# One opening with its gates on 128 partitions, and two matmul orders, in a gated delta rule block with mixture of experts

## The diff under test

The gates are laid out as 128 partitions (4 blocks of tokens by 32 heads) by 512 tokens: four groups of products write four row ranges of one bank each for b and a, and ScalarE, VectorE and TensorE work on tiles of 512 or 1,024 elements. The opening goes by quarters of the tokens: the square root and reciprocal become Ln and Exp, and statistics, normalising and transposing of the quarters are interleaved over the engines. The projections, taps and sums of item 0 for q and k, its gate load and its masks are done inside the opening, among the gates' steps, and the stream starts at the third filling slot. Clearing xacc and ssA and the update of nw1 go from VectorE to GpSimd. The clearing of a memory buffer (xd_dram) is still issued by SyncE, now ahead of the stream. In every slot, TensorE's first z tile comes ahead of the output projection of the item before, and the eight sums of squares are split: those for q stand behind the second z tile, those for k stay last. Cut to its core:

```diff
-        gy = ABf[0:NV, 0:2 * T]
-        gt = ABf[0:NV, 2 * T:4 * T]
-        gG = ABf[0:NV, 4 * T:5 * T]
-        gones = ABf[0:NV, 5 * T:5 * T + S]
+        G0 = 12 * 6 * P
+        gy = ABf[:, G0:G0 + 1024]
+        gt = ABf[:, G0 + 1024:G0 + 2048]
+        gG = ABf[:, G0 + 2048:G0 + 2560]
+        gones = ABf[:, G0 + 2560:G0 + 2560 + S]
...
-            for s in range(4):
+            for s in range(2, 4):
...
-                    if isinstance(it.n, int) and (it.n, it.s) == (-1, 1):
-                        sp.wait_ge(s_pool0, 2)
-                        sp.dma_start(xd_dram[0:T, :].rearrange("(p r) d -> p (r d)", p=P),
-                                     X[:, :, :].rearrange("p u i -> p (u i)")).then_inc(s_zero, 16)
-                        sp.wait_ge(s_gdve, 1)
-                        sp.dma_start(g_dram.rearrange("b h t -> h b t"), gG.rearrange("p (b t) -> p b t", b=NB))\
-                            .then_inc(s_gd, 16)
-                        sp.wait_ge(s_zero, 16)
-                        sp.wait_ge(s_gd, 16)
...
+                weights_kq(0)
+                for g in range(4):
+                    sp.dma_start(dta[g * NV:(g + 1) * NV, 0:1], dt_bias).then_inc(s_consts, 16)
+                    sp.dma_start(dta[g * NV:(g + 1) * NV, 1:2], A_log).then_inc(s_consts, 16)
+                sp.dma_start(nw1[:, :, :], norm_w).then_inc(s_consts, 16)
+                weights_v(0)
+                sp.wait_ge(s_gdve, 1)
+                for g in range(4):
+                    sp.dma_start(g_dram[2 * g:2 * g + 2].rearrange("b h t -> h b t"),
+                                 gG[g * NV:(g + 1) * NV, :].rearrange("p (b t) -> p b t", b=2)).then_inc(s_gd, 16)
+                sp.wait_ge(s_xn, NT)
+                sp.wait_ge(s_gd, 64)
+                sp.dma_start(GB[:, 0, :, :].rearrange("p (b v) t -> p b (v t)", b=2),
+                             g_dram[0:2, 0:2, :].rearrange("b v t -> b (v t)").partition_broadcast(P))\
+                    .then_inc(g_in[0].sem, 16)
+                sp.wait_ge(s_pool0, 2)
+                sp.dma_start(xd_dram[0:T, :].rearrange("(p r) d -> p (r d)", p=P),
+                             X[:, :, :].rearrange("p u i -> p (u i)")).then_inc(s_zero, 16)
+                sp.wait_ge(s_zero, 16)
+                sp.sem_inc(sp_seen, 1)
...
+                def gate_products(blk):
+                    pe.wait_ge(s_xte, 2 * blk + 2)
+                    pe.wait_ge(s_xlo, 2 * blk + 2)
+                    pe.wait_ge(s_split, 2)
+                    w = wz[:, :, 0:KC * 64].rearrange("p e (a c) -> p e a c", a=KC)
+                    for half in range(2):
+                        ins = split_product(bank[6 + half][blk * NV:(blk + 1) * NV, :], w,
+                                            slice(NV - NV * half, 2 * NV - NV * half), blk)
                     ins.then_inc(s_ba, 1)
-                pe.wait_ge(s_gdve, 1)
-                for t in range(NT):
-                    ins = nc.tensor.transpose(bank[6][:, t * NV:(t + 1) * NV], gy[:, T + t * P:T + (t + 1) * P],
-                                              ident[0:NV, 0:NV])
-                ins.then_inc(s_gt, 1)
-                pe.wait_ge(s_gact, 8)
-                pe.wait_ge(s_pool0, 2)
-                pe.wait_ge(s_tg, 1)
+
+                def gate_transposes():
+                    pe.wait_ge(s_gdve, 1)
+                    pe.wait_ge(s_gact, 2)
+                    for i in range(4):
+                        ins = nc.tensor.transpose(bank[6][:, i * P:(i + 1) * P], gy[:, 512 + i * P:512 + (i + 1) * P],
+                                                  ident[:, :])
+                    ins.then_inc(s_gt, 1)
...
-                def kq_sums(it, z_before):
-                    if not it.live:
-                        return
-                    wait(pe, kq_sq, it, 2)
+                def q_sums(it, z_before):
+                    if not it.live:
+                        return
+                    wait(pe, kq_sq, it, 1)
+                    wait(pe, kq_cv, it, 2)
                     if z_before.live:
                         wait(pe, z_ev, z_before, 1)
-                    for ct, sq in ((0, junk[:, :]), (1, cbuf[:, 0, :, :].rearrange("p b t -> p (b t)"))):
-                        for i in range(4):
-                            ins = mm(bank[0][:, 4 * ct + i:4 * ct + i + 1], sq[:, i * P:(i + 1) * P], onesc[:, :],
-                                     start=True, stop=True)
+                    for i in range(4):
+                        mm(bank[0][:, i:i + 1], junk[:, i * P:(i + 1) * P], onesc[:, :], start=True, stop=True)
+
+                def k_sums(it):
+                    if not it.live:
+                        return
+                    wait(pe, kq_sq, it, 2)
+                    for i in range(4):
+                        ins = mm(bank[0][:, 4 + i:5 + i], cbuf[:, 0, i // 2, (i % 2) * P:(i % 2 + 1) * P], onesc[:, :],
+                                 start=True, stop=True)
                     ins.then_inc(kq_ss.sem, 1)
...
                     phase5(it, 0)
                     phase1(it, 1)
+                    z_tile(it, 0)
                     project_out(before, 1)
-                    z_tile(it, 0)
                     phase6(it, 0)
                     phase2(it, 1)
                     v_transpose(i1, 1)
                     z_tile(it, 1)
+                    q_sums(i3, it)
                     phase7(it, 0)
                     phase3(it, 1)
-                    kq_sums(i3, it)
+                    k_sums(i3)
+
+
+                first = Item(0, 0)
+                pe.wait_ge(s_pool0, 1)
+                transpose_group(0)
+                transpose_group(1)
+                gate_products(0)
+                transpose_group(2)
+                gate_products(1)
+                kq_tile(first, 0)
+                transpose_group(3)
+                gate_products(2)
+                gate_products(3)
+                kq_tile(first, 1)
+                gate_transposes()
+                pe.wait_ge(s_pool0, 2)
+                q_sums(first, Item(-1, 1))
+                k_sums(first)
+                pe.wait_ge(s_tg, 1)
                 run_stream(slot)
...
             def _(act):
                 a = nc.scalar.activation
-                act.wait_ge(s_st, NT)
-                act.wait_ge(s_pool0, 2)
-                a(rstd[:, :], mv[:, :, 1], ACT.Sqrt, bias=epsb[:, 0:1]).then_inc(s_sq, 1)
-                for g in range(8):
-                    act.wait_ge(s_xt, g + 1)
-                    t4, kc = g // 2, g % 2
-                    a(xnT[:, 0, kc, t4 * 512:(t4 + 1) * 512], bank[2 + g % 4][:, :], ACT.Copy).then_inc(s_xte, 1)
-                act.wait_ge(s_consts, 48)
-                for i in range(8):
-                    half, blk = i // 4, i % 4
-                    act.wait_ge(s_ba, i + 1)
-                    o = gy[:, half * T + blk * 512:half * T + (blk + 1) * 512]
-                    if half == 0:
-                        a(o, bank[i % 2][0:NV, :], ACT.Identity, bias=dta[:, 0:1],
-                          scale=1.0 / W_SCALE).then_inc(s_gact, 1)
-                    else:
-                        a(o, bank[i % 2][0:NV, :], ACT.Copy, scale=-1.0 / W_SCALE).then_inc(s_gact, 1)
-                act.wait_ge(s_gact, 8)
-                nc.scalar.preload_act_table_set(EXP_SET)
-                a(gt, gy, ACT.Abs).then_inc(s_gact, 1)
-                act.wait_ge(s_gact, 9)
-                a(gt, gt, ACT.Exp, scale=-1.0).then_inc(s_gact, 1)
-                a(negA[:, :], dta[:, 1:2], ACT.Exp).then_inc(s_gact, 1)
-                act.wait_ge(s_gact, 11)
-                a(gt, gt, ACT.Ln, bias=1.0).then_inc(s_gact, 1)
-                act.wait_ge(s_gt, 1)
-                a(TG[:, :, :].rearrange("p t h -> p (t h)"), bank[6][:, :], ACT.Copy).then_inc(s_tg, 1)
+                def ln_scale(g):
+                    s4 = slice(4 * g, 4 * g + 4)
+                    act.wait_ge(s_st, 4 * g + 4)
+                    a(rstd[:, s4], mv[:, s4, 1], ACT.Ln, bias=epsb[:, 0:1]).then_inc(s_rl, 1)
+                    act.wait_ge(s_rl, g + 1)
+                    a(rstd[:, s4], rstd[:, s4], ACT.Exp, scale=-0.5).then_inc(s_sq, 1)
+
+                def take_xt(t4):
+                    for kc in range(KC):
+                        g = 2 * t4 + kc
+                        act.wait_ge(s_xt, g + 1)
+                        a(xnT[:, 0, kc, t4 * 512:(t4 + 1) * 512], bank[2 + g % 4][:, :], ACT.Copy).then_inc(s_xte, 1)
+
+                def gate_logs():
+                    act.wait_ge(s_ba, 4)
+                    act.wait_ge(s_consts, 144)
+                    a(gy[:, 0:512], bank[6][:, :], ACT.Identity, bias=dta[:, 0:1], scale=1.0 / W_SCALE).then_inc(s_gact, 1)
+                    a(gy[:, 512:1024], bank[7][:, :], ACT.Copy, scale=-1.0 / W_SCALE).then_inc(s_gact, 1)
+                    act.wait_ge(s_gact, 2)
+                    a(gt, gy, ACT.Abs).then_inc(s_gact, 1)
+                    act.wait_ge(s_gact, 3)
```

(195 more changed lines are left out.)

## The computation

```python
B, S, D, NK, NV = 8, 256, 256, 16, 32            # heads of 128
h = layernorm(x)
q, k, v, z = split(h @ W_qkvz.T);  b, a = split(h @ W_ba.T)      # b, a: one number per token and value head
q, k, v = split(silu(causal_conv4(concat(q, k, v))))
beta, g = sigmoid(b), -exp(A_log) * softplus(a + dt_bias)         # the gates
q, k = l2norm(q), l2norm(k)                       # sums of squares over 128
for t in range(S):                                # per head, in blocks of 128 in the kernel
    state = state * exp(g[t])
    state = state + outer(k[t], beta[t] * (v[t] - k[t] @ state))
    o[t] = q[t] @ state
x = x + (rmsnorm(o) * (1 + norm_w) * silu(z)) @ W_out.T
x = x + moe(layernorm(x))                         # 8 experts, top 1, and a shared one
```

## Where the time went without the edit

| | |
|---|---|
| median of 3 runs | 2371.64 us (2369.39 to 2379.78) |
| profiled execution, its own time | 2371.66 us |
| its span | 2369.9 us |
| PE, DVE, ACT, POOL busy | 2148.0 (91%), 1405.1 (59%), 1378.8 (58%), 1293.5 us (55%) |
| mean granted TensorE clock | 0.912 |
| PE busy in 0 to 40 us, 40 to 60 us, 60 to 90 us | 16.49, 0.00, 10.70 us |
| load of one item's gate rows (GB<-g_rows), issue to landing | 4.8 us |

### Its profile

The page is one execution under the profiler, slowest core; times in us unless marked ns, Lnnn a source line. Parts: engine busy times, 40 slices in busy tenths (PEclk is TensorE's granted clock), DMA queues, the critical chain, the costliest instruction groups (busy, mean ns, idle before and its releaser), DMA issues. The chain is left out here.

```text
span 2369.9 us, 43348 instructions
## 1 busy us (share of the span) xinstructions
PE 2148.0 (91%) x13764; PEld 1631.6 (69%) x13764; DVE 1405.1 (59%) x2557; ACT 1378.8 (58%) x3307; POOL 1293.5 (55%) x4298
## 2 busy tenths in 40 slices
PE   2569999999999999999999999999999999995894
PEld 1247777777777777777777777777777777774473
DVE  5346666666666666666666666666666666654211
ACT  3356666666666666666666666666666666642121
POOL 1175666566565665666655665666666666640202
PEclk8679999999999999999999999999999999997997
DMA  1222222222222222222222222222222222113124
GB/s 41 87 62 47 55 57 52 55 57 59 57 52 59 57 48 58 53 63 53 56 54 56 49 52 58 59 50 59 57 54 57 50 61 55 46 21 109 54 86 130
DMA packets 267378, 138.86 MB, mean 59 GB/s; under 512 B 214832, under 2 KB 233232, under 8 KB 267024
## 3 DMA queue, kind: packets, MB, share of 16 engines
q1 hardware_dynamic: 239760, 64.79, 12.4%
q10 hardware_dynamic: 25856, 67.11, 10.1%
q0 software_dynamic: 1536, 4.20, 0.6%
HBM read 110.62 MB, written 25.43 MB: 57 GB/s over the span
## 5 line engine op out<-in xcount | busy, mean ns | idle before, releaser
L1225 POOL TENSOR_TENSOR tmpL<-AL,XL 128x60 f32<-128x60 f32 (+24 forms) x1984 | 556.4, 280 | 587.8 <-DMA AL<-a_blocks 437.3
L1229 POOL TENSOR_TENSOR XL<-XL,tmpL 128x60 f32<-128x60 f32 (+24 forms) x1984 | 574.8, 290 | 155.3
L1024 DVE SCALAR_TENSOR_TENSOR cbuf<-bank,ckq,cbuf 128x510 f32<-128x510 f32 (+2 forms) x384 | 286.7, 747 | 98.1 <-ACT cbuf L773 88.8
L1024 DVE SCALAR_TENSOR_TENSOR cbuf<-bank,cv,cbuf 128x510 f32<-128x510 f32 (+2 forms) x384 | 286.1, 745 | 18.8 <-ACT cbuf L800 8.1
L1108 DVE STREAM_TRANSPOSE X<-Y 32x256 f32<-32x256 f32 x192 | 83.3, 434 | 336.7 <-DMA Y<-x_blocks 332.6
L614 PE MATMUL bank<-wo,zs 128*128 128x256 f32 x1024 | 245.7, 383 | 1.1 <-DVE zs L1081 0.9
L1019 DVE TENSOR_TENSOR AB<-E,bank 128x1024 f32<-128x1024 f32 (+1 forms) x256 | 231.7, 946 | 5.9 <-PE bank L511 3.6
L773 ACT ACTIVATE cbuf<-bank,ckq 128x512 f32<-128x512 f32 x128 | 87.8, 686 | 240.2 <-PE bank L415 228.3
L415 PE MATMUL bank<-xnT,wkq 128*128 128x512 f16 x768 | 191.1, 386 | 15.4 <-DVE cbuf L1024 13.4
L614 PEld LDWEIGHTS bank<-wo,zs 128*128 128x128 f32 x1024 | 184.8, 190 | 21.3 <-issue 1.5
L415 PE MATMUL bank<-xnT,wz 128*128 128x512 f16 (+1 forms) x816 | 197.2, 379 | 1.7 <-issue 1.7
(11 more groups left out here) (183 smaller groups left out, 4403.8 us busy)
## 6 DMA issues: line engine op xcount, KB each, us to landing
GB<-g_rows ACTq DMA_DIRECT2D x64, 512.0 KB, 4.8
AL<-a_blocks ACTq DMA_DIRECT2D x64, 512.0 KB
a_blocks<-AB SPq DMA_DIRECT2D x256, 32.0 KB, 1.7
x_blocks<-XL SPq DMA_DIRECT2D x64, 128.0 KB, 5.8
Y<-x_blocks SPq DMA_DIRECT2D x256, 32.0 KB, 2.1
AB<-in_W SPq DMA_DIRECT2D x12, 352.0 KB, 3.9
wst<-in_Wkq SPq DMA_DIRECT2D x16, 256.0 KB, 2.6
wst<-in_Wv SPq DMA_DIRECT2D x16, 256.0 KB, 2.5
```

What stands on the lines that cost most here:

```text
L1024: ins = v_.scalar_tensor_tensor(out=c, in0=ps[:, :, 0:S - d], scalar=taps[:, 3 - d:4 - d], in1=c, op0=ALU.mult, op1=ALU.add)
L1225: g_.tensor_tensor(t, a_blk[:, j, j + 1:BLK].unsqueeze(1).to_broadcast([P, k, m]), XL[:, r, 0:k, j].unsqueeze(2).to_broadcast([P, k, m]), ...
L1229: ins = g_.tensor_tensor(o, o, t, ALU.subtract)
```

## Forecast, written ahead of the run

The prediction took TensorE to work nearly without a gap in the stream and the serial chain through the gates to bound the opening. It took 36 us off there and 0 in the stream: 2371.6 - 36 = 2336 us, range 2320 to 2352 us.

## On the chip

Run time went down by 3.2%.

The changed kernel takes 2299.3 us (median of 4 runs, 2287.7 to 2301.7), the kernel before 2372.0 us (median of 4). The ratio is 0.968, 95% interval 0.964 to 0.972: 3.2% or 72.7 us faster. The profiled execution took 2301.72 us, its span is 2300.0 us.

A forecast was written before the change was run, and what follows sets the result against it.

The forecast's parts named there:

- the chain through the gates: In the opening: every engine stands behind this serial chain; shortening it was to start the stream 36 us earlier.
- The ScalarE passes: In the opening's gates: three long passes (abs, exp, log), estimated at 1.0 us each instead of 3.6 us.
- the store, the load and the masks: In the opening, behind the gates: gate store, load of item 0's gate rows and masks, some 10 us.
- The stream's third filling slot: At the end of the opening: it could go on at 52 to 56 us instead of 90.10 us.
- The clearing of the memory buffer: Ahead of the stream: it might hold the first block store by a few microseconds.
- the steady stream: The slots after the opening: same work in another order, so no gain or loss counted there.
- the wait at the slot's end: TensorE's wait for VectorE's transposes of the inverses, 1.63 us: left alone, 0 give or take 10 us over 64 slots.
- The way to the other side: In each slot: earlier q sums delay ScalarE's evictions and next decays, 0.8 us in each of 64 slots, giving 2387 us.

## Review

### Why the prediction was wrong

**The main cause.** The change took off 72.7 us (2372.0 to 2299.3 us) through two parts: with the old order in the slots the new opening took off 31.9 us, and with the old opening the new order in the slots took off 41.2 us. The prediction had the first and missed the second. The order acts through TensorE's clock. With the eight sums of squares together at the end of a slot, 2.0 us of one-column products stood right in front of the next slot, and at the start of 51 of 61 slots the clock was down from 2.4 to 1.2 GHz (counted by a pair of products there that takes 1.02 us at the one and 1.90 us at the other). With the q sums moved behind the second z tile it was down in 30. The changed kernel with only the sums put back together took 2324.6 us, with 51 fallen slots, and with only the z tile put back it took 2288.4 us, with 23, so the split is the cause and not the earlier z tile. Four extra one-column products per slot took 2347.6 us at the slot's end and 2303.5 us in its middle, so the place of such products makes the difference, not their number. Nor do longer waits explain it: among the slots that TensorE began without a wait, the clock had fallen in 50 of 70 in the three kernels with the sums together and in 0 of 74 in the four with one group of four, the k sums, at the end. That it matters that these products are one column wide, and not only that some group stands there, is argued and not shown: no kernel put wide products in that place.

**The opening was right in its path and near in size.** The prediction said that the chain through the gates sets when the stream starts, and that the change takes 36 us off it. The first full slot starts at 108.26 instead of 141.76 us, 33.5 us earlier, and the kernel with the opening alone measured 31.9 us. The ScalarE passes were put at 1.0 us and took 1.06. The gates were put to end near 43 us, and their transposes start at 47.57, 4.6 us later; the store, the load and the masks behind them were put at some 10 us and took 10.2, up to the first decays at 57.81 us. The stream's third filling slot was put at 52 to 56 us. Its first product does start at 53.28 us, but that product does not need the gate rows; the decays do, after GpSimd's wait for them ends at 56.49 us, and they start 33.0 us earlier than the 90.85 us of before. That is where 3 of the 36 us went. The clearing of the memory buffer, which was feared to hold the first block store, did not: it landed 11.5 us after its issue at 51.11 us, and the store left at 65.94 us, right behind VectorE's blocks.

**The step that failed: the steady stream, where "the work is the same, only in another order", was put at nothing.** In the sum only the wait at the slot's end was weighed, at 0 give or take 10 us; the duration of the products was taken as fixed, without a reason. The term was 36.4 us in the two traces (61 slots of 30.96 instead of 31.56 us). The work was indeed the same, but not its duration: TensorE was busy 1862.1 us for these slots before and 1808.2 us after. The profile of before held the sign against that. The group that opens a slot took 1.29 or 1.54 us in some slots and 0.87 us in others, and the granted clock of the stream was 0.93, with TensorE busy for 97% of it (1862.1 of 1924.9 us). Slots that began without any wait had fallen too, 18 of 24, so the waits alone could not be the reason.

**The wait at the slot's end.** The prediction said that the new order leaves the wait for the transposed inverses alone. In the trace it went from 58.0 to 70.7 us over 61 slots, and all of TensorE's gaps there grew by 17.4 us, which gave back part of the clock's gain. Why it grew is open. Shorter slots alone do not bring it: with the split and without the z tile's move the slots were shorter still, 30.68 us, and the wait was 57.6 us; with the z tile's move and without the split it was 54.6 us.

**The way to the other side did not come about.** The prediction's strongest reason for a slower kernel was that the q sums, now ahead of the state products, delay ScalarE's evictions and the next slot's decays by 0.8 us in each slot, 51 us in all. Even twice as many one-column products at that place, with 31.01 us a slot, left the slots shorter than the 31.56 us of before.

The Trainium skill, on the page TensorE: Matmul & The Clock Gate, in "What's actually happening" of Part 1, says that the gate passes half or all of the clock by how busy the engine has been lately, and by it the prediction had to ask what the order does to the clock. The traces here agree on the two levels: in the kernel before, the granted clock was 1.00 from 993.30 to 994.90 us and 0.50 from 995.00 to 998.00 us, and TensorE is recorded as busy all through and in the 2.0 us of one-column products ahead of it.

### What to carry to other kernels

Before counting 0 for a reordering of the same products, read the granted clock of the stretch and the durations of one group in several turns of the loop; if they come in two sizes, the order may be a lever. Here it paid to put thin products (of one column) behind wide ones and away from the place where the engine waits anyway. Count the waits beside the products: here 53.8 us of shorter products came with 17.4 us of longer gaps. And change one order at a time: of the two in this change only the split of the sums is shown to gain, and the earlier z tile is not.

### What the runs showed of the hardware that was not expected

One VectorE instruction in the new opening took 7.57 us, where its sixteen of the same shape have a median of 0.40 us (L1002 of the changed kernel, all its instructions):

```profile
L1002 DVE TENSOR_SCALAR AB<-xacc,GB,rstd x16: 380/404/7568, 9.1 to 28.4; 128x256 f32<-128x256 f32 x16
```

It is the first of the group of four that starts at 12.55 us, and GpSimd cleared two large tiles then (its timeline):

```profile
13.00 3.52 POOL L1251 MEMSET X<- 128x4096 f32 x1
16.45 3.52 POOL L1252 MEMSET Y<- 128x4096 f32 x1
```

It ends at 20.1 us, 0.1 us after the second clear does; the group's other three take 0.40 us each, up to 21.08 us. The same stall, of 7.56 to 7.58 us, stands in all five other kernels with this opening. In the kernel before, the two clears ran beside VectorE's statistics, from 3.03 to 10.0 us, which took 0.39 to 0.43 us each, as without the clears. The Trainium skill, on the page Advanced Engine Details and Errata, "Mode Summary", says: "The second Vector SBUF port is shared with GPSIMD, so GPSIMD instructions and 2p Vector instructions will interfere/block eachother". The coincidence agrees with that; no kernel was run with the clears elsewhere, so the cause is argued and not shown, and so is what the stall costs the opening. TensorE did wait 8.55 us for this group.
